# Linear attention: keys packed two heads to a 128-row tile, score products on 64 rows in the two halves of the array, one PSUM bank for each half

### What does this kernel compute?

```python
q = jax.nn.relu(_split_heads(x @ Wq)) + EPS          # (b, 16, n, 64)
k = jax.nn.relu(_split_heads(x @ Wk)) + EPS
v = _split_heads(x @ Wv)
k_cumsum = jnp.cumsum(k, axis=2)
context = jnp.cumsum(jnp.einsum('bhnd,bhne->bhnde', k, v), axis=2)
D_inv = 1.0 / jnp.einsum('bhnd,bhnd->bhn', k_cumsum, q)
attn = jnp.einsum('bhnd,bhnde,bhn->bhne', q, context, D_inv)
return attn.transpose(0, 2, 1, 3).reshape(b, n, H * DH) @ Wo + bo
```

### What was edited?

`kT` loses its dimension of two sides: a pair of heads fills the 128 rows, and nothing of it is set to zero beforehand. The keys are taken out of PSUM in two instructions of 128 rows, before in four of 64. Each product contracts over the 64 rows of its own head, rows 0 to 63 for side 0 and 64 to 127 for side 1. The products of side 0 go to one PSUM bank and those of side 1 to another; before, the four products of a step shared a bank and the steps alternated between two. The products of step j therefore wait for the mask of step j-1, before for that of step j-2. The masking instruction reads both banks and writes the same order as before.

```diff
-        kT = [sb(f"kT{i}", [P, PAIRS, 2, P]) for i in range(2)]
+        kT = [sb(f"kT{i}", [P, PAIRS, P]) for i in range(2)]
...
-        ps_products = [pb(f"ps_products{i}", [P, 4, P]) for i in range(2)]
+        ps_products = pb("ps_products", [P, 2, 4, P])
...
-            for t in kT + state:
+            for t in state:
                 pool.memset(t[:], 0.0).then_inc(cleared, 1)
...
                         if j == 0:
                             eng.wait_ge(q_held, 2 * g)
-                            eng.wait_ge(kT_held, 4 * g)
-                        if steady or j >= 2:
-                            eng.wait_ge(masked, 4 * (g - 1) + j - 1)
+                            eng.wait_ge(kT_held, 2 * g)
+                        if steady or j >= 1:
+                            eng.wait_ge(masked, 4 * (g - 1) + j)
                         for i in range(4):
                             pair, side = 2 * j + i // 2, i % 2
-                            last_mm = eng.matmul(ps_products[j % 2][:, i, :], kT[prev][:, pair, side, :], qT[prev][:, pair, :], start=True, stop=True)
+                            rows = slice(DH * side, DH * side + DH)
+                            last_mm = eng.matmul(ps_products[:, side, i // 2, :], kT[prev][rows, pair, :], qT[prev][rows, pair, :], start=True, stop=True)
                         last_mm.then_inc(products_ready, 1)
...
-                                             (kT_held, 4 * g + 2 * half + 2), (k_held, 2 * g + half + 1))[j]
+                                             (kT_held, 2 * g + half + 1), (k_held, 2 * g + half + 1))[j]
...
-            pe.wait_ge(cleared, 4)
+            pe.wait_ge(cleared, 2)
...
-                        eng.tensor_tensor(products[j % 2][:], ps_products[j % 2][:], causal[:].unsqueeze(1).to_broadcast([P, 4, P]), ALU.mult).then_inc(masked, 1)
+                        eng.tensor_tensor(products[j % 2][:].rearrange("p (a s) q -> p s a q", s=2), ps_products[:, :, 0:2, :],
+                                          causal[:].unsqueeze(1).unsqueeze(1).to_broadcast([P, 2, 2, P]), ALU.mult).then_inc(masked, 1)
...
                             elif j == 1:
-                                for side in range(2):
-                                    rows = slice(DH * side, DH * side + DH)
-                                    eng.tensor_scalar(kT[par][rows, cols, side, :], ps_proj[half][rows, :].rearrange("p (a b) -> p a b", b=P),
-                                                      0.0, FLOOR_C, ALU.max, ALU.add).then_inc(kT_held, 1)
+                                eng.tensor_scalar(kT[par][:, cols, :].rearrange("p a b -> p (a b)"), ps_proj[half][:], 0.0, FLOOR_C, ALU.max, ALU.add).then_inc(kT_held, 1)
```

More of the change, by code:

```diff
@@ L1878, in _ @@
             dve.tensor_scalar(gated_bias[:], mod[:, 1, 2, :], bias_o[:, 0:1], None, ALU.mult).then_inc(bias_ready, 1)
-            dve.wait_ge(cleared, 4)
+            dve.wait_ge(cleared, 2)
             def normalise(eng, T, j, par):
```

### What did one profiled run look like?

One profiled execution on the slowest core, in us unless ns is written; L12 is line 12 of the kernel. 1 busy time (PEld: TensorE's weight loads), 2 busy tenths in 40 slices (PEclk: granted clock), 3 DMA queues, 4 the chain that ended last, 5 costly groups with the idle time before them and its releaser, 6 DMA issues. The chain is left out here.

```text
span 3145.0 us, 72156 instructions
## 1 busy us (share of the span) xinstructions
PE 2773.0 (88%) x27244; PEld 1707.3 (54%) x27244; DVE 2465.1 (78%) x3103; ACT 2103.0 (67%) x3079; POOL 1353.7 (43%) x1211
## 2 busy tenths in 40 slices
PE   5899999997678988898989898989998898789997
PEld 3122222223546665656666566656565656478886
DVE  3899999992379797979888888879797979456664
ACT  2588888885168787877778787878787878311111
POOL 2000000000078685867586767767675858100000
PEclk7799999998589999999999999999999999889998
DMA  3011111110010001000100010001000000000001
GB/s 135 25 27 29 29 29 29 29 24 8 21 44 9 7 8 43 9 6 17 34 9 8 15 36 8 7 15 36 8 9 20 9 6 9 29 1 0 0 0 34
DMA packets 56463, 64.31 MB, mean 20 GB/s; under 512 B 24742, under 2 KB 38964, under 8 KB 55348
## 3 DMA queue, kind: packets, MB, share of 16 engines
q1 hardware_dynamic: 55380, 60.58, 7.1%
q10 hardware_dynamic: 864, 0.79, 0.1%
HBM read 36.69 MB, written 7.34 MB: 14 GB/s over the span
## 5 line engine op out<-in xcount | busy, mean ns | idle before, releaser
L886 DVE TENSOR_REDUCE a_minus_max<-a_ps_max 128x1 f32<-128x1024 f32 x512 | 597.0, 1219 | 57.4 <-PE a_ps_max L811 52.2
L794 ACT ACTIVATE a_expT<-a_ps_scoresT 128x512 f32<-128x512 f32 (+1 forms) x683 | 528.8, 808 | 78.3 <-PE a_ps_scoresT L829 67.5
L1178 POOL TENSOR_TENSOR b_turned_q<-b_rot_q,b_turned_q 128x1024 f32<-128x1024 f32 x96 | 226.4, 2358 | 267.3 <-DVE b_turned_q L1549 254.5
L844 PE MATMUL a_ps_out<-a_expT,v_aug 128*32 128x256 f32 x4096 | 327.9, 392 | 5.5 <-ACT a_outT L781 4.8
L1620 DVE STREAM_TRANSPOSE b_probsT<-b_probs 32x512 f32<-32x512 f32 x384 | 269.3, 701 | 11.9 <-POOL b_probs L1219 0.3
L765 POOL CAST a_max_hi<-a_minus_max 128x16 bf16<-128x16 f32 x32 | 6.3, 196 | 630.9 <-DVE a_minus_max L886 630.9
L1287 ACT ACTIVATE b_kT<-b_psD 64x512 f32<-64x512 f32 x384 | 226.0, 588 | 57.6 <-PE b_psD L1374 52.5
L829 PE MATMUL a_ps_scoresT<-a_q_op,a_k_op 26*128 26x512 bf16 x1024 | 247.2, 385 | 13.1 <-ACT a_expT L794 4.4
L1225 POOL TENSOR_TENSOR b_turned_k<-b_rot_k,b_turned_k 128x512 f32<-128x512 f32 x192 | 243.7, 1269 | 0.2 <-DVE b_turned_k L1549 0.2
L1185 POOL TENSOR_TENSOR b_rot_q<-b_turned_q,b_inv_norm 128x1024 f32<-128x1024 f32 x96 | 182.6, 1902 | 137.5 <-issue 137.5
L1219 POOL TENSOR_TENSOR b_probs<-b_probs,b_inv_sum 128x512 f32<-128x512 f32 x192 | 197.2, 1048 | 99.5 <-DVE b_inv_sum L1593 99.5
(11 more groups left out here) (296 smaller groups left out, 6078.2 us busy)
## 6 DMA issues: line engine op xcount, KB each, us to landing
b_v_edge<-b_v SPq DMA_DIRECT2D x96, 128.0 KB
b_w_qkv<-L_ffn_Wqkv SPq DMA_DIRECT2D x6, 1536.0 KB
a_q_op<-terms_q SPq DMA_DIRECT2D x128, 48.0 KB
a_k_op<-terms_k SPq DMA_DIRECT2D x128, 48.0 KB
joined<-a_outT SPq DMA_DIRECT2D x256, 16.0 KB
b_w_o<-L_ffn_Wo SPq DMA_DIRECT2D x6, 512.0 KB
a_q_op<-a_max_rows SPq DMA_DIRECT2D x128, 4.0 KB
b_w<-L_ffn_W SPq DMA_DIRECT2D x6, 341.0 KB
```

Source lines behind the costliest of these rows:

```text
L794: act.activation(expT[:, to:to + 512 * size], ps_scoresT[:, at:at + 512 * size], ACT.Exp, scale=SCALE_A).then_inc(exp_ready, 1)
L844: last_mm = pe.matmul(ps_out[lo:lo + 32, 256 * part:256 * part + 256], v_aug[:, b * T8 + kt, head, :], expT[:, at:at + 256], start=(kt == ...
L886: dve.tensor_reduce(minus_max[p % 2][:, side, 0, qt:qt + 1], ps_max[u % 2][:], AX.X, ALU.max, negate=True).then_inc(max_taken, 1)
L1178: pool.tensor_tensor(turned[:], rot[:], turned[:], ALU.add).then_inc(added, 1)
```

### How long did it take before?

| | |
|---|---|
| median of 3 runs | 3164.96 us (3159.8 to 3167.25) |
| the profiled execution's own time | 3146.96 us |
| its span | 3145.0 us |
| busy in the span | PE 88%, DVE 78%, ACT 67%, POOL 43% |
| score products, line 1780 | 2784.6 to 3091.3 us, 256 in 512 records, four to a step, 64 steps |
| keys out of PSUM, line 1924 | 64 instructions of 64x512, median 689 ns |
| mask, line 1903 | 64 instructions of 128x512, median 691 ns |
| L811, 24 rows, 512 columns, whole span | 1024 records, mean 396 ns |

### Faster or slower?

About level: a run takes 0.34% less time than it did.

The changed kernel takes 3146.83 us (median of 9 runs, 3144.62 to 3155.41). The kernel before, measured in the same series, takes 3158.44 us (9 runs, 3152.96 to 3167.25). The ratio is 0.9966 with a 95% interval of 0.9950 to 0.9981, which is 6 to 16 us saved out of 3158.

A forecast was written before the change was run, and what follows sets the result against it. The prediction took TensorE to bound the kernel where the change acts. From 3165 us it took off 15 us for the products and 3 us for the memsets, giving 3147 us, with a range of 3131 to 3162.

The forecast's parts named there:

- TensorE bounds the stage: Linear attention: TensorE busy in all 40.00 us of a stretch, VectorE in 24.50; what TensorE's stream loses comes off the time.
- The products would save 15 us: Four products of each linear attention step: 0.66 us instead of 0.90, 0.24 us saved, 64 times.
- a full overlap (0.45 us): Products on separate row groups run fully side by side: a step comes to 0.45 us, saving 29 us.
- weight loads that don't overlap (0.80 us): Products bound by their weight loads, read as 100 ns each: a step stays at 0.80 us, saving 6 us.
- The doubt about a full overlap: First attention: two side-by-side records take 0.39 us, but 0.42 us pass to the next group, so throughput gains less than in full.
- The way to the other side: Float32 halves don't overlap, 128 full-row/half-row changes cost about 0.1 us each: 13 us lost, 3 gained, 3175 us; slower 0.07.
- The memsets would give 3 us: Start of the stage: two memsets of the keys, 3.56 us, ran ahead of everything else; about 3 us of that goes.
- The later wait and the single set of buffers would cost nothing: Products' added wait for the previous step's mask costs nothing; that step's outputs, ahead in TensorE's order, waited for it too.
- The keys' eviction is off the path but for the first tile: VectorE's key evictions, four of 689 ns a tile becoming two: the saved work is off the path except in the first tile.

### Why was the prediction right about the time and wrong about its largest term?

The forecast was 3147 us with a range of 3131 to 3162, 18 us below the 3165 us known then; 3146.83 us was measured. The time was hit, but partly by luck: in the larger series the kernel before takes 3158.44 us, so the saving is 11.6 us between the medians, 6 to 16 us by the interval, and the forecast 18 us lies outside that. The traces account for 7.5 us from the start of the changed stage to the end. The code ahead of it is the same in every kernel, and ended between 2766.6 and 2779.8 us in the eight profiled executions, so what the medians show beyond 7.5 us is not put down to the change.

**The main cause.** The products of the two halves do overlap in full, and nearly all of what that saves is paid back in changing the array between 128-row and 64-row work. Four products hold TensorE for 0.64 us instead of 0.90. With all four on the same 64 rows they hold it for 1.09 us, so the overlap is worth 0.44 us a step, 28 us in 64 steps. But each of the 128 passages (into the products and out of them, in every step) costs 0.20 us, some 25 us. A steady step went from 4.19 to 4.14 us, no more. That the passage is what costs was shown by changing the number of passages. With the products of two steps made together, half as many passages, two steps took 7.88 us instead of 8.28 and the kernel took 3131.03 us, 0.9922 times the kernel before (0.9897 to 0.9947). With one 128-row matmul put into the middle of each step's products, twice as many passages, a step grew by 0.62 us, of which that matmul's own two records account for 0.22, and the kernel took 3185.17 us, 1.009 times the kernel before. What the profile shows at a passage is that the weight load starts together with its matmul; elsewhere it starts 0.1 us or more ahead. What fills the 0.20 us inside the array no record shows.

The price stood already in the trace of the kernel before. Once in each tile the transposes are followed by the sums for the state (line 1836), whose weights fill only 64 of the array's 128 columns:

```profile
2997.30 0.39 PE L1823 MATMUL c_ps_turn<-ident,c_attn 128*128 128x128 f32 x2
...
2997.61 1.13 PEld L1836 LDWEIGHTS c_ps_out<-c_v,c_k 128*64 128x64 f32 x32 [0.17 <-issue]
2997.61 1.26 PE L1836 MATMUL c_ps_out<-c_v,c_k 128*64 128x65 f32 x32
```

These transposes hold TensorE for 0.31 us, ahead of the 128-row products for 0.22, and the load starts with its matmul there too. It is the same 0.1 us on the near side of a passage that the changed kernel has ahead of its products.

The Trainium skill, "TensorEngine Tiling (Array Packing)", section Key Properties, says that a change of tiling mode drains TensorE, while different tiles load and multiply in parallel. The traces agree with both: 0.20 us for each passage, and 0.44 us a step from the overlap.

**TensorE bounds the stage: right.** It was busy in 40.00 of 40 us before and after, at a granted clock of 1.00 (2.4 GHz), and what came off its stream came off the stage.

**The products would save 15 us: the term that was mis-sized; it is 4.** The prediction put them at 0.66 us instead of 0.90, and they measured 0.64. But that figure was built as a middle between a full overlap (0.45 us) and weight loads that don't overlap (0.80 us). Neither held it back: in the middle of a group, pairs follow each other by 111 ns with both halves' loads included. The doubt about a full overlap came from one place of the first attention, where 0.42 us go by from two side-by-side matmuls of 512 columns to the next group. A few rows earlier in the same trace it is 0.23 us, and of the pairs between 390 and 480 us 26 have 0.23 to 0.26 us and 15 have 0.43:

```profile
400.01 0.39 PE L811 MATMUL a_ps_max<-a_k_op,a_q_op 24*128 24x512 bf16 x2
400.24 0.38 PE L829 MATMUL a_ps_scoresT<-a_q_op,a_k_op 26*128 26x512 bf16 x1
```

So that one place doesn't show that a pair falls short of a full overlap; what held its successor back was not looked into.

What lifts the group from 0.45 to 0.64 us is the passage, and the passage also lengthens what stands on either side (0.32 instead of 0.22 us for the transposes ahead, 2.05 instead of 1.95 us for the projection behind). A sum over the changed group alone misses these two 0.1 us, which is 13 us in 64 steps.

**The way to the other side: half right.** It had no overlap and 0.1 us a passage, and gave 3175 us. The overlap was complete and the passage costs twice that. The price was in the prediction's hands as a risk, and missing from its sum.

**The memsets would give 3 us: right.** Both kernels' stage begins behind them, and it is 3.5 us earlier without them; with the two memsets alone put back, the 3.5 us returned (5.42 us from the first memset to the first copy, against 1.91).

**The later wait and the single set of buffers would cost nothing: right.** With the two banks, the single set and the later wait put into the kernel before, and its products left on 128 rows, the step stayed at 4.19 us and the rest of the program at 378.4 us.

**The keys' eviction is off the path but for the first tile: right.** VectorE's busy time fell from 24.50 to 22.15 us of 40 with no idle time of TensorE to remove. In the first tile TensorE did wait for it before:

```profile
2780.33 1.10 PE L1798 MATMUL c_ps_proj<-c_w_k,c_hs 128*128 128x512 f32 x2 [0.54 <-DVE c_kT L1924]
...
2781.68 1.12 PE L1798 MATMUL c_ps_proj<-c_w_k,c_hs 128*128 128x512 f32 x2 [0.25 <-DVE c_kT L1924]
```

In the changed kernel these two waits (0.54 and 0.25 us) are gone. Yet from the first copy of the tokens to the first product 11.2 us go by, before 11.3. In the same stretch TensorE ran at a granted clock of 0.50 (1.2 GHz) for 5.5 us from its first projection (2778.10 to 2783.59 us), before for 3.2 us (2774.32 to 2777.48). This took back about what the waits gave; that the one is the price of the other was not tested.

### What carries over to other kernels?

When matmuls are moved to half of the rows, count the passages between full-row and half-row work, not only the matmuls: here one passage costs as much as nearly two float32 records of 128 columns (0.20 against 2 x 0.111 us), and a group of four products earns barely more than its two passages. Gather as many half-row matmuls as the buffers allow between two passages; with eight instead of four, the time from the start of the changed stage to the end fell by 23.5 us instead of 7.5, of which 3.5 are the memsets in both (0.78% of the whole for 0.34%), and no new wait was needed: the keys and queries of all pairs are there before the first step. And read a group's cost from the start of its predecessor to the second record of its successor, since the price shows at the borders, in rows of other instructions.

### What did the runs show of the hardware that was not expected?

- The price of the passage is not idle time of the matmuls in the profile. Their busy time stayed at 40.00 of 40 us while 0.39 us of each step were lost; the first record of a new shape is merely longer (373 instead of 272 ns for the products, with ends that are modelled). It shows in the weight loads: they stand idle for 0.17 us ahead of the products, and the first one starts with its matmul and not 0.11 us ahead.
- The order of the products inside a group doesn't matter. With side 0, side 0, side 1, side 1 the group took 0.65 us, as with the sides in turn (0.64), and the paired records started 14 ns apart instead of 7. The second half thus doesn't seem to wait for the first half's second product. The records don't name their rows, so this is worked out: with one half alone the records started singly, the last of two products 436 ns after the first, and the group took 1.09 us; had the second half's two products begun only behind that, the group would have taken some 0.97 us (an estimate: 436 ns, three more intervals of 111 ns and the 202 ns to the next group). The Trainium skill, "TensorE: Matmul & The Clock Gate", says in Part 2 (What happens when you issue a matmul) that matmuls stay in program order and only weight loads are pulled ahead; here the 0.65 us speak against that across halves, and the measurement decides.
- The passage costs the same whether one half is used or both: 213 ns from the first record to the next and 202 ns to the next group, with all products on rows 0 to 63.
